# Attention with row tiles, keys and queries placed by DMA, four score banks and one pair of banks for transposed scores

## The diff under test

- Keys and queries: the selection products (KD, QD) and their copies by ScalarE are gone. Small DMAs copy 16 rows of the high and low parts into place: two heads share a slot, one in partitions 0 to 63 and one in 64 to 127, 24 transfers of 32 KB for each group of heads.
- Score products use 48 (scores) or 50 (transposed scores) rows, in row tiles at partition 0 or 64.
- Scores have four banks, transposed scores one pair, items one bank. One exponential reads both banks of the pair (1024 columns). In self-attention one maximum covers two banks.
- The maxima's two rows per head are sent into the queries by four DMAs a step.
- The sums: the reciprocal is taken of the whole 128 x 512 tile, four DMAs shift its sum rows to the value rows, then a multiplication follows; the SUM and R products are gone.
- Scores are taken one step and a half ahead; the hardware loop over batches is unrolled.
- The selection constant and its load are gone.

```diff
-    S_BANK, C_BANK, ITEM_BANK, O_BANK = 0, 2, 5, 7
+    S_BANK, C_BANK, ITEM_BANK, O_BANK = 0, 4, 6, 7
...
+    def scores_of(q, u):
+
+        group, s = (q + 1, HALF + 2 * u) if u < UNITS // 2 else (q + 2, 2 * u - HALF)
+        return [(group, s), (group, s + 1)] if group < STEPS_ else []
...
+                def place(b, g):
+
+                    c = g // 2
+                    sp.wait_ge(low_ready, b * SPLITS + SPLIT_OF["Q", c] + 1)
+                    if b:
+                        sp.wait_ge(scoresT_ready, ((b - 1) * HG + g + 1) * SCORES)
+                    for head in range(4 * g, 4 * g + 4):
+                        rows = slice(HD * (head % 8), HD * (head % 8) + HD)
+                        for w, (at, parts) in enumerate(((KT, (0, 1, 0)), (QT, (0, 0, 1)))):
+                            for n, part in enumerate(parts):
+                                to = 64 * (head % 2) + HD * n
+                                sp.dma_start(at[to:to + HD, head // 2, :].bitcast(F32),
+                                             (base_h, base_l)[part][rows, c, w, :].bitcast(F32)).then_inc(placed[g], 16)
...
+                def shift(q):
+
+                    sp.wait_ge(inverse_step, 2 * q + 1)
+                    for j in range(4):
+                        sp.dma_start(inv[PAD * j:PAD * j + HD, q % 2, :], inv[PAD * j + HD:PAD * (j + 1), q % 2, :]
+                                     ).then_inc(shifted, 16)
...
+                def scores(pair):
+
+                    for q, s in pair:
+                        b, g = divmod(q, HG)
+                        n, t, j = q * SCORES + s, s // 4, s % 4
+                        if s == 0:
+                            pe.wait_ge(placed[g], PLACED * (b + 1))
+                        if n >= 4:
+                            pe.wait_ge(max_ready, n - 3)
+                        at, p = slice(64 * (j % 2), 64 * (j % 2) + 3 * HD), GP * g + j // 2
+                        pe.matmul(psum[:, S_BANK + n % 4, :], QT[at, p, t * P:(t + 1) * P], KT[at, p, :],
+                                  start=True, stop=True, tile_position=(64 * (j % 2), 0)).then_inc(scores_ready, 1)
+
+                def scores_transposed(q, u):
+                    g, t, p = q % HG, u // 2, GP * (q % HG) + u % 2
+                    c = 2 * (UNITS * q + u)
+                    if u == 0:
+                        pe.wait_ge(rows_in, 64 * (q + 1))
+                    if c:
+                        pe.wait_ge(probs_ready, c)
                     if cross:
...
+                        for i in range(2):
+                            pe.matmul(psum[:, C_BANK + i, :], ident_b, mask_biasT[:, t, :],
+                                      start=True, stop=False)
+                    for i in range(2):
+                        at = slice(64 * i, 64 * i + 3 * HD + 2)
+                        pe.matmul(psum[:, C_BANK + i, :], KT[at, p, t * P:(t + 1) * P], QT[at, p, :],
+                                  start=not cross, stop=True, tile_position=(64 * i, 0)).then_inc(scoresT_ready, 1)
...
+                    act.activation(probsT[:, t % 2, 2 * (u % 2):2 * (u % 2) + 2, :], psum[:, C_BANK:C_BANK + 2, :],
+                                   ACT.Exp).then_inc(probs_ready, 2)
...
+                def invert(q):
+                    dve.wait_ge(o_out, q + 1)
+                    dve.reciprocal(inv[:, q % 2, :], OT[:, q % 2, :]).then_inc(inverse_step, 1)
+
+                def normalise(q):
+                    o = OT[:, q % 2, :]
+                    dve.wait_ge(shifted, 64 * (q + 1))
+                    dve.tensor_tensor(o, o, inv[:, q % 2, :], ALU.mult).then_inc(inverse_step, 1)
...
+                    for u, (early, late) in enumerate(items(q)):
+                        for item in early:
+                            read_item(item)
+                        for score in scores_of(q, u):
+                            maximum(*score)
+                        if normed_tiles < LN * TT:
+                            layer_norm_tile(b + 1, normed_tiles, steps)
+                            normed_tiles += 1
+                        if u == 2 and q > 0:
+                            invert(q - 1)
+                        if u == 4 and q > 0:
+                            normalise(q - 1)
+                        for item in late:
+                            read_item(item)
```

More of the change, by code:

```diff
@@ L100, in put @@
             units[u][late].append(item)
[L102 to L133, removed]
-        return units
[L136 to L149, removed]
+        if cross and b + 1 < B and g == 0:
+            put(1, "T", b + 1, 0, late=True)
+            put(3, "T", b + 1, 1, late=True)
@@ new lines, in items @@
+        if b + 1 < B and g == 1:
+            put(0, "T", b + 1, SRC * KC - 2, late=True)
+            put(1, "T", b + 1, SRC * KC - 1, late=True)
+            put(3, "K", b + 1, 0)
+            put(4, "Q", b + 1, 0)
+            put(6, "V", b + 1, 0, late=True)
+            put(7, "V", b + 1, 1, late=True)
+        if b + 1 < B and g == 2:
+            put(1, "K", b + 1, 1)
+            put(2, "Q", b + 1, 1)
+        if cross and b + 1 < B and g == 3:
+            for t in range(TT - 1):
+                put(2 * t + 2, "MT", b + 1, t, late=True)
@@ new lines, in items @@
+        if cross and b > 0 and g == 0:
+            put(2, "MT", b, TT - 1, late=True)
+        if q + 1 < STEPS_:
+            put(5, "M", *divmod(q + 1, HG))
+        if b > 0 and g == 0:
+            put(6, "OUT", b - 1, 0, late=True)
+            put(7, "OUT", b - 1, 1, late=True)
+        return units
+    first_items = [("T", 0, i) for i in range(SRC * KC)] + [("K", 0, 0), ("Q", 0, 0), ("V", 0, 0), ("V", 0, 1)]
+    between = [("K", 0, 1), ("Q", 0, 1)] + [("MT", 0, t) for t in range(TT if cross else 0)]
@@ L150, in attention @@
+    last_items = [("OUT", B - 1, 0), ("OUT", B - 1, 1)]
+    NUMBER = {}
+    for item in first_items + between + [("M", 0, 0)]:
+        NUMBER[item] = len(NUMBER)
+    for q in range(STEPS_):
+        for early, late in items(q):
+            for item in early + late:
+                NUMBER[item] = len(NUMBER)
+    for item in last_items:
+        NUMBER[item] = len(NUMBER)
     SPLIT_OF = {("T", i): i for i in range(SRC * KC)}
     SPLIT_OF.update({(kind, c): SRC * KC + 2 * c + i for c in range(KC) for i, kind in enumerate(("K", "Q"))})
+    def scores_of(q, u):
+        group, s = (q + 1, HALF + 2 * u) if u < UNITS // 2 else (q + 2, 2 * u - HALF)
+        return [(group, s), (group, s + 1)] if group < STEPS_ else []
@@ L327, in _ @@
                     dve.tensor_scalar(bias_kq[:, :, 1], bias_kq[:, :, 1], SCORE_SCALE, None, ALU.mult).then_inc(prep, 1)
[L329 to L336, removed]
+                    dve.wait_ge(prep, 1)
                 dve.wait_ge(z_ready, 1)
@@ L367, in _ @@
                     pool.wait_ge(wo_cleared, 1)
[L368 to L372, removed]
+                for n, at in enumerate((KT[32:64].bitcast(F32), KT[96:P].bitcast(F32), V[:])):
+                    pool.memset(at, 1.0).then_inc(cleared, 1)
+                    pool.wait_ge(cleared, n + 1)
                 for i, ((hi, lo), one) in enumerate(zip(weights, wide)):
@@ L376, in _ @@
                 pool.wait_ge(w_low, len(weights))
[L379 to L406, removed]
[L408 to L411 removed]
+        item_bank = psum[:, ITEM_BANK, :]
@@ L414, in _ @@
                     sp.dma_start(mask[:], mask_rows[0]).then_inc(mask_in, 16)
[L415 to L419, removed]
-                        sp.dma_start(mask[:], mask_rows[bass.ds(b, 1)].rearrange("o p t s -> (o p) t s")
-                                     ).then_inc(mask_in, 16)
+                    sp.wait_ge(low_ready, KC)
+                    sp.dma_start(CTX[:], ctx_rows[1]).then_inc(ctx_in, 16)
+                for g in range(HG):
+                    place(0, g)
+                send_rows(0)
+                for q in range(STEPS_):
+                    b, g = divmod(q, HG)
+                    if g == 0 and b > 0:
+                        place(b, 3)
+                    if b + 1 < B and g >= 2:
+                        place(b + 1, g - 1)
+                    if cross and b + 1 < B and g == 1:
+                        sp.wait_ge(mask_ready, (b + 1) * TT)
+                        sp.dma_start(mask[:], mask_rows[b + 1]).then_inc(mask_in, 16)
+                        if b + 2 < B:
+                            sp.wait_ge(low_ready, (b + 1) * SPLITS + KC)
+                            sp.dma_start(CTX[:], ctx_rows[b + 2]).then_inc(ctx_in, 16)
+                    if q > 0:
+                        shift(q - 1)
+                    if q + 1 < STEPS_:
+                        send_rows(q + 1)
+                    if b + 1 < B and g == 1:
+                        place(b + 1, 0)
+                shift(STEPS_ - 1)
             @block.gpsimd
@@ L488, in step @@
-                def step(b, g, n, first, last):
-                    for u, (early, late) in enumerate(items(g, first, last)):
```

(167 more changed lines are left out.)

417 lines of the change are left out of this document (141 added, 276 removed).

## What the kernel has to compute

```python
x = x + self_attention(_layernorm(x))            # 4 x 512 tokens, width 256, 16 heads of 16
x = x + cross_attention(_layernorm(x), ctx, ctx, mask)
x = x + experts(_layernorm(x))                   # 4 MLP and 4 KAN experts, top 2 of 8
# both attentions, per batch and head:
scores = einsum('bhqd,bhkd->bhqk', q, k) / sqrt(16)
scores = where(mask == 0, -1e9, scores)          # cross-attention only
out = einsum('bhqk,bhkd->bhqd', softmax(scores), v)
# then the output projection, its bias and the residual
```

## The kernel as it stood

| | us |
|---|---|
| median of the runs | 2421.38 |
| the profiled execution | 2431.87 |
| its span | 2430.0 |

### One profiled run, no edit

One profiled execution on the slowest core, in us unless ns is written; L12 is line 12 of the kernel. 1 busy time (PEld: TensorE's weight loads), 2 busy tenths in 40 slices (PEclk: granted clock), 3 DMA queues, 4 the chain that ended last, 5 costly groups with the idle time before them and its releaser, 6 DMA issues. The chain is left out here.

```text
span 2430.0 us, 37921 instructions
## 1 busy us (share of the span) xinstructions
PE 2090.1 (86%) x12304; PEld 1641.4 (68%) x12304; DVE 1526.2 (63%) x2948; ACT 1123.2 (46%) x1606; POOL 651.2 (27%) x532
## 2 busy tenths in 40 slices
PE   2898899489999996976969694889999999999995
PEld 1565555355555545765858583778988998898895
DVE  8666665465565546585837481666776776777674
ACT  2666666246565551321212121544664664565552
POOL 3222121424133113068777762000000001001001
PEclk9999999789999996888989796999999999999997
DMA  2000000100000008075757689999998999999962
GB/s 73 1 1 0 0 0 1 56 18 27 10 17 1 0 1 225 33 247 189 262 181 264 202 302 342 422 369 356 385 389 344 384 386 353 377 386 372 357 265 70
DMA packets 142039, 465.69 MB, mean 192 GB/s; under 512 B 20803, under 2 KB 92738, under 8 KB 112656
## 3 DMA queue, kind: packets, MB, share of 16 engines
q1 hardware_dynamic: 134960, 457.68, 49.5%
q0 software_dynamic: 7008, 7.18, 1.6%
HBM read 379.39 MB, written 87.56 MB: 192 GB/s over the span
## 5 line engine op out<-in xcount | busy, mean ns | idle before, releaser
L1777 PE MATMUL psum<-k_w,k_basis_h 128*128 128x256 f32 (+1 forms) x3648 | 815.4, 320 | 35.4 <-DVE k_basis_l L1851 35.4
L1777 PEld LDWEIGHTS psum<-k_w,k_basis_h 128*128 128x128 f32 x3648 | 600.0, 190 | 95.8 <-DVE k_basis_l L1851 18.3
L1777 PE MATMUL psum<-k_w,k_basis_l 128*128 128x256 f32 (+1 forms) x1824 | 581.0, 319 | 0.0
L1777 PEld LDWEIGHTS psum<-k_w,k_basis_l 128*128 128x128 f32 x1824 | 345.5, 189 | 28.2
L1746 ACT ACTIVATE k_square<-k_a,marks 128x1024 f32<-128x1024 f32 x152 | 173.8, 1143 | 386.8 <-DVE k_a L1870 302.0
L1724 POOL DMA_INDIRECT out<-k_Y,k_token x38 | 66.5, 1749 | 882.7 <-DVE k_Y L1918 791.6
L1851 DVE SCALAR_TENSOR_TENSOR k_basis_l<-k_square,k_basis_h 128x1024 fp32r<-128x1024 f32 x228 | 279.4, 1226 | 7.8
L819 DVE CUSTOM_DVE_ANT_0 psum<-psum,x_mask_bias 128x512 f32<-128x512 f32 x256 | 176.3, 704 | 142.6 <-PE psum L596 111.2
L1487 ACT ACTIVATE m_hidden<-psum,m_b 128x512 f32<-128x512 f32 x128 | 88.1, 688 | 370.1 <-PE psum L1427 332.6
L1749 ACT ACTIVATE k_square<-k_square 128x1024 f32<-128x1024 f32 x228 | 242.1, 1062 | 7.2
L822 DVE TENSOR_REDUCE s_neg_max<-psum 128x1 f32<-128x512 f32 x256 | 168.2, 687 | 97.7 <-PE psum L596 97.7
(11 more groups left out here) (319 smaller groups left out, 3700.9 us busy)
## 6 DMA issues: line engine op xcount, KB each, us to landing
k_w<-w_split SPq DMA_DIRECT2D x76, 2048.0 KB, 9.7
k_w<-w_split SPq DMA_DIRECT2D x152, 1024.0 KB, 8.4
c_raw<-in_kan_sl_W SPq DMA_DIRECT2D x64, 512.0 KB, 5.9
w_split<-c_high SPq DMA_DIRECT2D x64, 512.0 KB, 2.9
w_split<-c_low SPq DMA_DIRECT2D x64, 512.0 KB, 4.0
listed<-d_blank SPq DMA_DIRECT2D x1, 8712.0 KB, 28.4
k_taken<-listed SPq DMA_DIRECT2D x20, 264.0 KB, 2.8
x_mask<-in_mask SPq DMA_DIRECT2D x4, 1024.0 KB, 5.4
```

The source lines that it names most:

```text
L1777: ins = pe.matmul(o, x[:, r, q, at], w[:, part, q, :], start=(first and q == 0 and i == 0 and opens), stop=(last and q == 3 and i == 2), s ...
```

## Timing with the edit

New time over old: 1.067, so slower.

| | us |
|---|---|
| before, median | 2421.9 |
| after, median of 4 runs | 2584.81 (2581.15 to 2586.14) |
| ratio | 1.067, 95% interval 1.0652 to 1.0689 |
| the profiled execution after, its span | 2586.14, 2584.3 |

The kernel became 162.9 us slower; 2,305 us had been predicted. The page's line of engine totals, after: TensorE's busy share fell from 86% to 77%, although the span is longer.

What follows compares the result with a forecast made beforehand. TensorE bounded the attentions before; relieved, it would no longer set the end, with VectorE next and the bank pair a chain. Savings of 15 x 3.3 + 15 x 4.5 = 117 us, starts about even, gave 2,305 us, range 2,205 to 2,400.

Steps and rivals of the forecast that it cites:

- the row halves overlap and the selection products go: Score products: pairs in two row halves overlap, selection products vanish; TensorE falls to some 14 us a step (self), 18 (cross).
- the starts end about even: Starts and ends of the attentions: about no change in time, since the placement transfers replace selection.
- late transfers are only a risk: Each step: 32 small transfers might land late, stalling VectorE at the normalising product; 3 us more a step, 2,510 us.
- the prediction's own worst case: Late transfers, or row halves not overlapping under a lower TensorE clock: 3 us more a step, 2,510 us.
- "slower": Whole kernel: the outcome of a longer time than before, given a chance of 0.14; faster had 0.83.
- a step takes 18.5 us (self) and 21.2 us (cross): Attention steps: length forecast with waits, from 21.8 us (self) and about 25.7 us (cross) before.
- The reciprocal's length: VectorE, normalising: the new 512-wide reciprocal takes 3.5 us, from 155 ns fixed and 6.5 ns an element.
- VectorE's sum: VectorE's work in a step after the change: 16.5 us (self) and 17.8 us (cross), including the new reciprocal.
- 15 x 4.5 us would go in the cross steps: Cross-attention: each of 15 steps saves 4.5 us, from about 25.7 to 21.2 us.
- the single pair of banks makes a chain that sets the step: Transposed scores: products, exponential, products take about 1.75 us a unit, 14 us a step, about 20 with two mask products.
- The risk named: TensorE: if row halves do not overlap, being less busy, it gets a lower clock; 3 us more a step, 2,510 us.

## Afterwards

### Why the prediction was wrong

The prediction was 2,305 us, faster by 117 us; the kernel took 2,584.8 us against 2,421.9 before (ratio 1.067, 1.0652 to 1.0689), slower by 163 us.

**The main cause: small transfers in one queue in order.** A step is the work on one group of four heads of one batch; each attention has 16. For each group the change places keys and queries with 24 DMAs of 32 KB, and in each step it sends the row maxima into the queries, and shifts the inverted sums to the rows of the values, with 8 more, all issued by SyncE. SyncE spends 0.59 us on each, one every 0.63 us, so a group takes 15 us, while the 16 DMA engines are busy for 13% to 16% of the steps. That costs twice.

- In the steps, the placement of the next batch stood ahead of the shift of the inverses. Once a batch two groups stood there, 48 transfers in 31 us: VectorE waited 16.6 us for the shift, and TensorE 13.6 us for VectorE. With the same transfers issued behind the shift and the maxima's rows, and nothing else changed, the kernel took 2,496.4 us, 88 us less; its steps took 103 us less, more than the 91 us that they had lost to the change. With the later batches not placed at all the kernel took 2,476.4 us, 108 us less (a single run). So what the steps lost to the change, they lost to the order in the queue.
- At the start of each attention, 4 x 24 = 96 transfers stood ahead of the first maxima's rows: from 42.4 to 103.9 us in self-attention. The two starts grew by 70 us. With the queries' half issued by ScalarE they shrank by 37 us, and the kernel took 2,456.0 us, 129 of the 163 us back. That the other half costs as much again (about 33 us) is an estimate; it was not tried.

**Step by step.**

- *That the row halves overlap and the selection products go: right.* A pair of transposed score products takes 0.50 us at the upper clock level; one product before took 0.40 us (median). TensorE was busy for 17.0 us of a step (self) and 19.9 us (cross), where 14 and 18 had been forecast; with a higher clock (0.87 and 0.94 in place of 0.72 and 0.83, without the reciprocal and its shift) it came to 14.4 and 18.1. It no longer sets the end.
- *That the starts end about even, since transfers replace selection: this step failed first.* No duration of an issue had been put into the sum. It was 96 x 0.64 = 61 us of queue in each start, and the two starts grew by 70 us.
- *That late transfers are only a risk (3 us more a step, 2,510 us): the mechanism was named in the prediction's own worst case, and "slower" had a chance of 0.14 in all.* The steps did grow by 3.4 us (self) and 2.7 us (cross): the worst case had their size, and what it lacked was the starts. The 32 transfers of a step that places come to 20 us of issue, as long as the step forecast, and the queue works in order. The case was the likely one.
- *That a step takes 18.5 us (self) and 21.2 us (cross), 595.5 us for the 30 steps counted: wrong by 185 us.* They took 780 us; 677 us with the placement issued behind the shift; 678 us with half of the placement on ScalarE; and 604 us with that and without the reciprocal and its shift, the division left out (the kernel then took 2,381.7 us, 74 us less). So the order in the queue is about 100 us of the error and the new way to normalise about 72 us. The reciprocal's length was forecast well (3.5 us; it took 3.34 us; the 155 ns taken as fixed do not follow from the one maximum of 687 ns alone, but with the 1,214 ns of a maximum over 1,024 after the change they come to 160 ns), and VectorE's sum was not too small: it was busy for 13.9 and 15.0 us a step, where 16.5 and 17.8 had been forecast. The sum took the order as free. The reciprocal stands ahead of the last maxima and TensorE's next products behind these: TensorE's waits at that place fell from 32.8 to 2.4 us in both attentions when the reciprocal and the shift were left out. The other 42 us are not separated; VectorE's waits for the shift were 24 and 18 us in the kernel that had it. Moving the reciprocal behind the maxima was not tried.
- *That 15 x 4.5 us would go in the cross steps: 22 us of that were never there.* The forecast took 25.7 us for a cross step before, from the number of mask products in a window of 340 us; from the first to the last reciprocal a step took 24.2 us.
- *That the single pair of banks makes a chain that sets the step: open.* With two pairs for transposed scores, and two banks for scores in place of four, the time was 2,454.8 us against 2,456.0: TensorE waited for the maxima in place of the exponentials. A self step took 0.5 us more and a cross step 1.1 us less; the two changes of banks were not tried apart.
- *The clock.* The risk named was a lower clock if the row halves did not overlap; they did, and it fell all the same. After the change the granted clock in the attentions' steps was 0.72 (self) and 0.83 (cross), before 0.97 and 0.99: a mix of the two levels, 1.2 and 2.4 GHz. In the step with the wait of 13.6 us, TensorE had been busy for 3.9 of 6 us when the pairs went from 0.50 to 0.79 us, and the granted clock was 0.50 in all of the next 40 us. This makes the waits dearer, but no run takes it away by itself. Without the reciprocal and the shift it rose from 0.77 to 0.88 in self-attention (117 to 270 us) with no product added. With the score products issued twice it rose by 0.04 to 0.06 and the time stayed (2,461.0 against 2,456.0 us). What the clock alone costs stays open.

The Trainium skill, DMA: Bandwidth & Descriptors, Anatomy of one DMA — SWDGE (gpsimd) path, puts the sequencer's dispatch at about 50 ns and says that most of a transfer's fixed time is the receipt. That is said of DMAs issued by GpSimd, and no row here measures it. For SyncE's queue the trace shows 1.9 us from issue to landing and 0.59 us to issue each. The Trainium skill, DMA: Bandwidth & Descriptors, Rules for kernel authors, says that spreading DMAs over issuing engines saves only issue time. The trace agrees, and here issue time, and what stood behind it in the queue, was the cost: 129 us less with the queries on ScalarE.

### What to carry to other kernels

Count DMA issues, not only bytes: multiply the number of transfers in a queue by the issue time that the queue's own timeline shows, and compare that with the step. In a queue that works in order, put what somebody waits for ahead of what is only needed a step later. And when work moves to an engine that has room by busy time, ask what stands behind it in that engine's list: a reciprocal of 3.3 us and the shift behind it cost 2.4 us a step, on an engine that was busy for 14 to 15 of 22 to 24 us.

### What the runs showed of the hardware

- The issue of a DMA on SyncE takes about the same time for 4 KB (the maxima's rows, 0.56 us) as for 32 KB (0.59 us); on ScalarE it took 0.61 us for 32 KB.
- A reciprocal of 512 elements a partition takes 3.34 us, 4.9 times a maximum over 512 (0.69 us).
- Two products in row halves at partitions 0 and 64, 50 rows each, take 0.50 us together at the clock's upper level (granted clock 1.00, 257 to 264 us) and 0.79 us at the lower one (0.50, 288 to 300 us).
